# A fused two-layer block with routed experts: four orders of issue changed at the border into the expert stage

**Profile.** One profiled execution on the slowest core, in us unless ns is written; L12 is line 12 of the kernel. 1 busy time (PEld: TensorE's weight loads), 2 busy tenths in 40 slices (PEclk: granted clock), 3 DMA queues, 4 the chain that ended last, 5 costly groups with the idle time before them and its releaser, 6 DMA issues.

```text
span 635.0 us, 7059 instructions
## 1 busy us (share of the span) xinstructions
PE 558.5 (88%) x1751; PEld 257.9 (41%) x1762; DVE 480.8 (76%) x627; ACT 334.9 (53%) x542; POOL 336.8 (53%) x330
## 2 busy tenths in 40 slices
PE   0008999999999979899999999999999688999996
PEld 0003444444435424444444444444444233444443
DVE  5897997997975758997895896995120278999972
ACT  4264654745732142554746333333564488988862
POOL 5877675775742756666574572842116834334100
PEclk9999999999999989989999999999999988999999
DMA  6547457356310564258569787785436945666653
GB/s 236 157 147 255 134 217 246 103 175 224 117 33 17 218 213 133 85 165 253 174 204 261 235 278 209 181 282 184 144 109 124 176 72 99 134 126 143 139 108 116
DMA packets 85669, 105.14 MB, mean 166 GB/s; under 512 B 44608, under 2 KB 56512, under 8 KB 82176
## 3 DMA queue, kind: packets, MB, share of 16 engines
q1 hardware_dynamic: 59440, 67.98, 35.1%
q0 software_dynamic: 9488, 24.39, 16.2%
q10 hardware_dynamic: 16704, 12.33, 6.5%
HBM read 72.43 MB, written 22.54 MB: 150 GB/s over the span
## 4 chain that ended last, share of the span: by engine, by line
PE 66%; DVE 11%; issue 9%; POOL 8%; ACT 4%; DMA 1%; ACTq 1%; POOLq 0%; DVEq 0%
PE bank L1070 22%; PE bank L1112 12%; PE bank L1180 8%; PE bank L1146 7%; PE bank L1054 4%; PE bank L989 4%; PE bank L968 3%; DVE both L1234 3%; PE bank L1037 3%; POOL both L584 2%; DVE fwd L1213 2%; POOL src L572 2%; POOL slot_rows L623 2%; DVE fwd L1216 1%; POOL both L589 1%
## 5 line engine op out<-in xcount | busy, mean ns | idle before, releaser
L1070 PE MATMUL bank<-wexp,work 128*128 x368 | 167.0, 598 | 0.8 <-issue 0.8
L1234 DVE RECIPROCAL both<-both 128x512 f32<-128x512 f32 x32 | 107.1, 3348 | 8.0 <-POOL both L584 7.9
L1070 PEld LDWEIGHTS bank<-wexp,work 128*128 128x128 f32 x368 | 68.8, 192 | 79.7 <-issue 79.7
L572 POOL TENSOR_TENSOR src<-src,kT 128x512 f32<-128x512 f32 x32 | 41.2, 1287 | 104.7 <-ACT src L710 95.9
L1112 PE MATMUL bank<-wexp,work 128*128 x184 | 82.7, 592 | 0.0
L1260 DVE SCALAR_TENSOR_TENSOR work<-work,bank 128x512 f32<-128x512 f32 x39 | 26.6, 681 | 59.8 <-ACT work L729 59.7
L1146 PE MATMUL bank<-region,wexp 128*128 128x512 bf16 x250 | 60.2, 389 | 6.0 <-ACT wexp L903 4.1
L1180 PE MATMUL bank<-region,wexp 128*128 128x512 bf16 x251 | 58.1, 383 | 1.8 <-DVE wexp L1428 1.6
L1037 PE MATMUL bank<-region,wexp 128*128 128x512 f32 x128 | 59.1, 605 | 0.0
L1054 PE MATMUL bank<-region,wexp 128*128 128x512 f32 x128 | 57.6, 592 | 0.0
L1112 PEld LDWEIGHTS bank<-wexp,work 128*128 128x128 f32 x184 | 34.9, 190 | 43.5 <-issue 43.5
(11 more groups left out here) (160 smaller groups left out, 965.4 us busy)
## 6 DMA issues: line engine op xcount, KB each, us to landing
wexp<-in_expert_w_dram SPq DMA_DIRECT2D x24, 1024.0 KB, 6.3
slot_rows<-work SPq DMA_DIRECT2D x24, 256.0 KB, 3.9
work<-slot_rows ACTq DMA_DIRECT2D x92, 64.0 KB, 3.6
slot_out<-work ACTq DMA_DIRECT2D x23, 256.0 KB, 5.0
kT<-in_ft_dram SPq DMA_DIRECT2D x19, 256.0 KB, 2.6
tx<-in_xt_dram SPq DMA_DIRECT2D x16, 256.0 KB, 2.9
work<-in_w1t_dram SPq DMA_DIRECT2D x16, 256.0 KB, 3.2
work<-in_w2t_dram SPq DMA_DIRECT2D x16, 256.0 KB, 3.8
```

What stands on the lines that cost most here:

```text
L572: g.tensor_tensor(out=src[:, 1], in0=src[:, 0], in1=kT[:, n % 3], op=ALU.mult).then_inc(s_pre, 1)
L1070: last = mm(ps[:, :], xeT[:, s % 2, k, :], wexp[:, bass.ds(at + (m_ * KC + k) * F, F)], start=k == 0, stop=k == KC - 1)
L1234: v_.reciprocal(h_den, h_den).then_inc(s_rec, 1)
```

**Timings so far.**

| what | value |
|---|---|
| median of 3 runs | 635.54 us |
| the profiled execution | 636.71 us, span 635.0 us |
| TensorE matmul busy | 558.5 us (88%) |
| VectorE busy | 480.8 us (76%) |
| ScalarE busy | 334.9 us (53%) |
| GpSimd busy | 336.8 us (53%) |
| mean granted TensorE clock | 0.984 |
| chain of work that ended last | TensorE 66%, VectorE 11%, issue 9%, GpSimd 8%, ScalarE 4% |

**Task.**

```python
def _bi_wkv(r, k, v, w, u, time_emb):        # both scans, then num / den
    ...
    num = nf + nb - ekv + euk * vf
    den = df + db - ek + euk
    base = jax.nn.sigmoid(r.astype(jnp.float32)) * (num / jnp.maximum(den, 1e-08))
    out = base * (0.8 + 0.2 * tf)

# first net
logits = x @ router_w
expert_idx = jnp.argmax(logits, axis=-1)
score = jax.nn.sigmoid(jnp.max(logits, axis=-1))
xs = x * score[:, None]
for e in range(n_experts):
    m = (expert_idx == e)[:, None]
    xe = jnp.where(m, xs, 0.0)
    h = jax.nn.silu(xe @ gate_w[e]) * (xe @ up_w[e])
    out = out + jnp.where(m, h @ down_w[e], 0.0)
shared = jax.nn.silu(x @ shared_gate_w) * (x @ shared_up_w) @ shared_down_w
# out + shared

# second net, after its own scans
h = _bitlinear(x, w1)                        # weights rounded to -1, 0, 1, inputs to 8 bits
h = jax.nn.gelu(h, approximate=False)
out = _bitlinear(h, w2)
```

**Change tried.** Four orders are changed; nothing that is computed is.

1. ScalarE: the copies of the shared expert's last four down products out of PSUM (`down_copy`) are issued ahead of the loads of the rows of tiles 0 to 3, not behind them. In the expert stage `source` stands ahead of `xe_load(s + 4)`.
2. VectorE: the rows of tile 0 are turned ahead of that step's `invert`, not behind it. `route_2` stands ahead of `gate_t` of step 12.
3. TensorE: at step 12 the last `logit_rows` stand inside `down`, ahead of its last matrix instructions, and the routing counts ahead of the last quarter of the gate product.
4. TensorE: the two table entries of a tile are read once, by `e_entry` two tiles ahead, not by two `value_load` in front of each of its three products.

```diff
--- before.py
+++ after.py
@@ -816,12 +816,12 @@
                 c = k % 4
                 done = k // 4 * 4
                 if z == NCH + 3:
+                    down_copy(NT - 4)
+                    down_copy(NT - 3)
                     act.wait_ge(s_scat, 16 * NT)
                     act.wait_ge(s_stat, NU)
                     xe_load(0)
                     xe_load(1)
-                    down_copy(NT - 4)
-                    down_copy(NT - 3)
                 if 4 <= k < NT and c == 0:
                     down_copy(k - 2)
                 if c in (1, 2) and 0 <= k < NT:
@@ -854,10 +854,10 @@
                     for t in ytok_tiles(k + 1):
                         ytok_copy(t)
                 if z == NCH + FIRST:
+                    down_copy(NT - 2)
+                    down_copy(NT - 1)
                     xe_load(2)
                     xe_load(3)
-                    down_copy(NT - 2)
-                    down_copy(NT - 1)
                 if z == NCH + 2:
                     act.wait_ge(s_sq, 1)
                     a_(wq[:, :, 1:2], wq[:, :, 0:1], ACT.Sqrt).then_inc(s_sq, 1)
@@ -879,10 +879,10 @@
                     he_copy(s)
                 for j in ratios_of(s)[1:]:
                     r_out(j)
+                if n is not None and n + 1 < 2 * NCH:
+                    source(n + 1)
                 if s + 4 < NS:
                     xe_load(s + 4)
-                if n is not None and n + 1 < 2 * NCH:
-                    source(n + 1)
                 for u in units_of(s):
                     ternary(u)
             a_(sc[:, 0, 15:16], half[:], ACT.Gelu)
@@ -977,7 +977,7 @@
                     pe.wait_ge(s_rev, j)
                 four(YPS, lambda q: yslot[:, j % 8, q * P:(q + 1) * P], ident[:], s_rtr)
 
-            def down(*tiles):
+            def down(*tiles, amid=None):
 
                 for m in tiles:
                     pe.wait_ge(s_h, 4 * (m // 4) + KF - 1)
@@ -988,6 +988,8 @@
                     for j in range(KF - 1):
                         mm(down_bank(m)[:, :], shT[:, m // 4 % 2, j, m % 4 * P:(m % 4 + 1) * P], wsh[:, 2, j, :],
                            start=j == 0, stop=False)
+                if amid:
+                    amid()
                 j = KF - 1
                 for m in tiles:
                     pe.wait_ge(s_h, 4 * (m // 4 + 1))
@@ -1010,6 +1012,14 @@
                 for q in range(TQ):
                     last = mm(MPS[:, q * E:(q + 1) * E], lgT[:, q * P:(q + 1) * P], sel[:], start=True, stop=True)
                 last.then_inc(s_lgtr, 1)
+
+            def counts():
+
+                pe.wait_ge(s_wsum, 1)
+                mm(MPS[:, 384:386], ones[:], wsum[:], start=True, stop=True)
+                pe.wait_ge(s_oh, 1)
+                mm(MPS[:, 128:256], upper, rt[:, 5, :], start=True, stop=True)
+                mm(MPS[:, 256:384], ones[:], rt[:, 5, :], start=True, stop=True).then_inc(s_cum, 1)
 
             def y_tr(tiles):
                 for t in tiles:
@@ -1029,23 +1039,18 @@
                 if c == 0:
                     logits(b)
                 if k == NT - 4:
-                    down(k - 1)
-                    logit_rows(b)
+                    down(k - 1, amid=lambda: logit_rows(B - 1))
                 if k >= 2:
                     pe.wait_ge(s_gt, k - 1)
                 for j in range(KC):
+                    if k == NT - 4 and j == KC - 1:
+                        counts()
                     last = mm(GPS[k % 2][:, :], wsh[:, 0, j, c * P:(c + 1) * P], yb[:, j, :],
                               start=j == 0, stop=j == KC - 1)
                     if j == KC - 1:
                         last.then_inc(s_g, 1)
                 if c == 0 and b < B - 1:
                     logit_rows(b)
-                if k == NT - 4:
-                    pe.wait_ge(s_wsum, 1)
-                    mm(MPS[:, 384:386], ones[:], wsum[:], start=True, stop=True)
-                    pe.wait_ge(s_oh, 1)
-                    mm(MPS[:, 128:256], upper, rt[:, 5, :], start=True, stop=True)
-                    mm(MPS[:, 256:384], ones[:], rt[:, 5, :], start=True, stop=True).then_inc(s_cum, 1)
                 tiles = ytok_tiles(k)
                 y_tr(tiles[0:1] if k != NT - 2 else [NT - 1])
                 if k >= 2:
@@ -1071,22 +1076,23 @@
                               start=k == 0, stop=k == KC - 1)
                 last.then_inc(done, 1)
 
-            def e_weights(s):
-                return pe.value_load(tabi[0:1, 1, s:s + 1], min_val=0, max_val=WE)
-
-            def e_loaded(s, m):
-                pe.wait_ge(s_wl[m], pe.value_load(tabi[0:1, 0, s:s + 1], min_val=16, max_val=16 * E))
+            entry = {}
+
+            def e_entry(s):
+
+                entry[s] = (pe.value_load(tabi[0:1, 1, s:s + 1], min_val=0, max_val=WE),
+                            pe.value_load(tabi[0:1, 0, s:s + 1], min_val=16, max_val=16 * E))
 
             def e_gate(s):
-                at = e_weights(s)
-                e_loaded(s, 0)
+                at, loaded = entry[s]
+                pe.wait_ge(s_wl[0], loaded)
                 pe.wait_ge(s_xeT, s + 1)
                 pe.wait_ge(s_gt, NT + s - 1)
                 e_product(0, GPS[s % 2], s_g, at, s)
 
             def e_up(s):
-                at = e_weights(s)
-                e_loaded(s, 1)
+                at, loaded = entry[s]
+                pe.wait_ge(s_wl[1], loaded)
                 pe.wait_ge(s_h, NT + s)
                 e_product(1, UPS[0], s_u, at, s)
 
@@ -1096,8 +1102,8 @@
                 four(HTP, lambda q: hE[s % 2][:, q * P:(q + 1) * P], ident[:], s_ehtr)
 
             def e_down(s):
-                at = e_weights(s)
-                e_loaded(s, 2)
+                at, loaded = entry[s]
+                pe.wait_ge(s_wl[2], loaded)
                 pe.wait_ge(s_ehT, s + 1)
                 if s == 0:
                     pe.wait_ge(s_dn, NT)
@@ -1114,6 +1120,8 @@
                 last.then_inc(s_eo, 1)
 
             pe.wait_ge(s_tab, 1)
+            e_entry(0)
+            e_entry(1)
             e_gate(0)
             e_up(0)
             for s in range(NS):
@@ -1127,6 +1135,8 @@
                     r_tr(j)
                 if s + 1 < NS:
                     e_up(s + 1)
+                if s + 2 < NS:
+                    e_entry(s + 2)
                 e_down(s)
 
             def q1_tr(t):
@@ -1328,10 +1338,11 @@
                 if k == NT - 4:
                     logits(k // 4)
                     route_in()
+                    route_2(dve, st, v_)
                 if ks:
                     gate_t(ks[0])
-                if k == NT - 4:
-                    route_2(dve, st, v_)
+                if k == NT - 1:
+                    rows_turned(0)
                 if n is not None:
                     invert(n)
                 if ks:
@@ -1344,7 +1355,6 @@
                     gate_t(ks[1])
                     hidden(ks[1])
                 if k == NT - 1:
-                    rows_turned(0)
                     rows_turned(1)
                 if n is not None and z >= NCH:
                     quotient(n)
```

**Forecast.** The prediction took VectorE's chain to the hidden rows as the bound at the border, with tile 2's rows as floor. Savings of 0.8 us (reads), 1.3 us (clock) and 0.4 us (chain) made 2.5 us: 633.0 us, range 630.5 to 636.2 us.

**After the run.** Run time went down by 0.52%.

The changed kernel takes 632.38 us (median of 20 executions, 630.89 to 634.10), the kernel before 636.03 us in 20 executions. The ratio is 0.9948, with an interval of 0.9936 to 0.9960: 3.3 us less, 2.5 to 4.1 us (the two medians lie 3.65 us apart). Its profiled execution took 633.78 us, the third slowest of the 20, with a span of 632.0 us and a mean granted clock of 0.992 (before: 636.71, 635.0 and 0.984).

The account below looks back on a forecast made before the run.

Parts of the forecast that it names:

- The experts start 6 to 7 us earlier, and most of that goes no further: At the border TensorE loses its 4.52 us wait, starting experts 6 to 7 us earlier, but then waits longer for VectorE.
- ScalarE's tanh for the first tile's hidden rows stays near 250.9 us, and VectorE's chain up to the second tile's gains 0.4 us: Tanh stays behind 4.23 us of transfer issues for tiles 2 and 3; earlier routing steps give VectorE's chain 0.4 us.
- 0.8 us for reading a tile's two table entries once, ahead of need: Behind tile 1's hidden rows, a 0.84 us issue gap, taken for table reads before the up product, goes: 0.8 us saved.
- 1.3 us for a fall of TensorE's clock that goes away: Behind tile 1's pause, eight instructions take 5.39 us, not 3.60; about 1.3 us saved, since longer pauses may keep clock low.
- VectorE's hidden rows of tile 2, ready 2.68 us ahead of TensorE before, are the floor: At tile 2, rows ready at 278.90 us, turned at 281.58 us, limit the gain; TensorE then runs without gaps.
- The strongest other way: Copies and turn delay VectorE's chain about 1 us, longer pauses cost 2 us of clock, against 0.8 us saved: about 638 us.

Follow-up runs that it names:

- the first experiments: Four runs: table reads alone on the kernel before; old reads, all four copies or routing steps put back in the changed kernel. Kernel before beside them: 635.82 us.

**Why the prediction was right.**

The time was right: 633.0 us was forecast, in 630.5 to 636.2 us, and 632.38 us measured. That an earlier start of the experts is mostly lost in a wait for VectorE was right too. But two terms of the sum, which added up to 2.5 us, were mis-sized in opposite directions, and it is partly luck that the total came so close.

**The main cause.** VectorE finishes the hidden rows of the second expert tile (tile 1) earlier, because the routing steps come earlier and because the tanh in front of the first tile's hidden rows no longer stands behind two copies. In the profiles TensorE turns the second tile's rows at 265.15 us, not 267.55 us, 2.40 us earlier, and the kernel takes 3.3 us less. With the routing steps alone put back the kernel took 633.54 us, with the second pair of ScalarE's four copies alone put back behind the row loads 633.08 us, against 632.38 us; the intervals overlap, but six of seven and five of five executions lie above 632.38 us. A kernel with every change but the table reads took 632.63 us, and one with the table reads alone 636.10 us, no less than the kernel before. So the reordering carries the gain. The profiles add to the 2.40 us the end of a 0.84 us gap and 1.79 us of lower clock behind it, and take back 1.71 us in a later wait; how much of these the other executions have is open. The turn of the first tile's rows ahead of the inversion and the order of `source` and `xe_load` were not run by themselves. From its first step behind GpSimd's product to the next scans VectorE took 15.06 us before (229.26 to 244.32 us), 15.47 us in the changed kernel and 14.32 to 15.56 us in all six kernels with the turn moved, which settles neither a gain nor a loss by it. An earlier `source` had nothing to give VectorE there: in the kernel before it waits for nothing between 252.86 and 291 us.

**The experts start 6 to 7 us earlier, and most of that goes no further: right.** The start moved from 243.84 to 237.06 us, and TensorE then waited 2.73 and 1.32 us for hidden rows. With the first two copies put back behind the loads the experts started at 241.80 us, 4.7 us later, and the kernel took 632.02 us, no loss.

**ScalarE's tanh for the first tile's hidden rows stays near 250.9 us, and VectorE's chain up to the second tile's gains 0.4 us: wrong.** This is the step that failed. The tanh came at 248.59 us and the chain gained 2.4 us. I had moved the two copies from behind the 4.23 us in which ScalarE's queue issues transfers to ahead of them and left the total as it was. In fact ScalarE computes them at 245.34 and 245.81 us while its queue goes on issuing, and the eight issues take 3.70 us (244.79 to 248.49 us), as long as the 3.70 us with that pair put back alone, so that ahead of the loads the copies are nearly free; put back alone, they made the tanh 0.90 us later. Some 0.9 us more were there already at the scans (243.40 against 244.32 us): the scatter begins at 202.06 us, not 203.37 us, and VectorE's step behind GpSimd's product comes at 227.93 us, not 229.26 us. I had let that gain run out on its way; some 0.4 us of it did.

**0.8 us for reading a tile's two table entries once, ahead of need: wrong.** The gap of 0.84 us did vanish from behind tile 1's rows. But the reads alone brought a ratio of 1.0010 (0.9993 to 1.0026), and putting them back cost 0.25 us in the medians, too little to tell from zero. In the profile of the reads alone a new wait of 0.75 us stands in front of tile 3's down product. The prediction had TensorE run without gaps behind tile 2 and did not ask for a later wait.

**1.3 us for a fall of TensorE's clock that goes away: open.** In the two profiles eight instructions take 5.39 us before and 3.60 us after, 1.79 us. But the profiled execution of before is not typical: its mean granted clock was 0.984, and of the 21 executions beside the first experiments 4 had that (median 636.34 us), 9 had 0.987 (636.16 us) and 8 had 0.989 (634.53 us). Executions of that one kernel at 0.987 or less thus took 1.6 to 1.8 us longer than those at 0.989, and of the changed kernel's 20 executions 18 had 0.991 or more, while the two at 0.989 were the slowest (633.81 and 634.10 us). But part of the higher mean is the fall in front of the experts, which cost nothing in the end (with only the first two copies put back twelve instructions there took 7.08 us again, and the kernel 632.02 us), and no run here isolates how much of the 3.3 us is due to fewer falls of the clock.

**VectorE's hidden rows of tile 2, ready 2.68 us ahead of TensorE before, are the floor: right, and not the last one.** In the changed kernel they are ready at 276.48 us and TensorE turns them at 276.54 us, so that slack is used up. A second floor lay behind it, at tile 3, where TensorE waits 1.71 us. ScalarE's queue there, in the changed kernel:

```profile
286.11 0.81 ACT L794 ACTIVATE tx<-tx,magic,wq 128x512 f32<-128x512 f32 x1 [5.89 <-DMA tx<-in_w2t_dram]
...
289.33 0.81 ACT L794 ACTIVATE tx<-tx,magic,wq 128x512 f32<-128x512 f32 x1 [1.65 <-DMA tx<-in_w2t_dram]
...
292.92 0.60 ACT L769 ACTIVATE work<-bank 128x512 f32<-128x512 f32 x1
```

The copy that the down product needs (L769) ends at 293.52 us and the product starts at 293.73 us; the "issue" in its bracket is this copy, which the profile with only the first two copies put back names at this place (a wait of 1.99 us). It stands in order behind the second net's weights, which land late. In the kernel before it ended at 294.18 us, 0.66 us later, while the product came at 296.63 us and did not feel it. The profiles give the wait and its chain; no run removed it. The Trainium skill, "DMA: Bandwidth & Descriptors", section "Issuing engines are not separate DMA queues", says that transfers begun by different engines share the same 16 DMA engines and interleave. The trace agrees in the slowest of them only: between 280 and 290 us the DMA engines are 97% busy (83% before), and the weight transfers issued by GpSimd between 262 and 300 us took up to 10.3 us (7.7 us before), but 6.3 us in the median (6.5 us before).

**The strongest other way** was a VectorE chain delayed by 1 us by the copies and the turn, with 2 us of lower clock behind longer pauses. The chain came 2.4 us earlier instead: tile 0's rows had landed in time, and VectorE turned them at 234.45 us without idling. Behind the pause of 2.73 us the clock stayed up in the profile.

**What to carry to other kernels.**

Find the engine whose chain releases the bottleneck at the border, here VectorE, and count a reordering first by how far it moves that chain: of 6.8 us of earlier start 4.7 us could be put back at no cost, while steps that made the hidden rows 0.8 and 0.9 us later raised the median by 1.2 and 0.7 us. Behind each saving ask for the next wait in line, also one that the profile before does not show because there is slack in front of it; a gap of 0.84 us closed alone gave nothing, and a wait of 0.75 us stood further on. The same issue of transfers took 3.70 us in one profile and 4.23 us in another, so a shift of some tenths should be read in more than one. And one profiled execution may hold a fall of the clock that the median lacks, so compare its mean granted clock with those of the other executions before a term is built on it.

**What the runs showed of the hardware.**

ScalarE computes while its queue issues transfers: two copies of 0.58 and 0.59 us began between issues at 245.34 and 245.81 us, and the eight issues took 3.70 us, no longer than without copies among them, while the same two behind the issues put off the tanh by 0.90 us.

The clock of TensorE went to its lower level (1.2 GHz) after some pauses at the border and not after others of like length. These are TensorE's stretches in the changed kernel and in the one with the second pair of copies put back (stretch, length, busy time, granted clock, DMA share, GB/s):

```profile
250.00:255.00 5.00, 4.09 (x12) 1.00 0.24 55
255.00:260.00 5.00, 3.74 (x9) 1.00 0.48 155
```

```profile
250.00:255.00 5.00, 3.79 (x11) 0.51 0.21 52
255.00:260.00 5.00, 5.00 (x11) 0.80 0.48 149
```

It held after a pause of 2.73 us in the changed kernel, and fell after one of 2.72 us with all four copies put back behind the row loads, after 1.63 and 0.84 us with four transposes between them in the kernel before, and after 2.13 and 1.21 us with the second pair of copies put back. It also fell after 1.99 us in front of tile 3's down product with the first pair back, where the changed kernel's 1.71 us left it up. It did not fall after single pauses of 1.28 to 1.32 us. What it cost depended on place: 5.29 or 5.39 us for eight instructions, not 3.60, where TensorE had no further wait, and nothing where the next wait took it up, as at 251 us with the old table reads. The Trainium skill, "TensorE: Matmul & The Clock Gate", section "What's actually happening", says that the gate is set by how busy the engine has been recently; the falls behind pauses agree, and pauses of 2.72 and 2.73 us with different outcomes show that the length of one pause does not settle it.
